# A language-model tower on one core: two attention chunks in float16 parts, and the work around them moved

## The chip, the cores and the metric

The kernel runs on one core of a Trainium2 chip. The metric is the time of one execution on the device, in microseconds (us). Three runs before the change took 340.15 us in the median (339.98 to 341.53). One further execution was profiled; everything that is read from the trace belongs to that one.

## The reference, cut to what matters

There are 16 batches of 1024 tokens with width 64. Everything is float32.

```python
# 1. token MLP (rank-one in the token value), hidden 128
h = tok_mlp(x)                                   # layernorm, exact gelu inside
# 2. attention of each batch with itself, no projections
n = _layernorm(h)                                # over the 64 values of a token
scores = einsum('bnd,bmd->bnm', n, n) / sqrt(64)
h = h + einsum('bnm,bmd->bnd', softmax(scores), n)
# 3. routed feed-forward: each group of 256 tokens goes to one of 16 experts
f = relu(_layernorm(h) @ Wi.T + bi)
for l in range(2):
    f = relu(shared_l(f) + expert_l[route](f) + f)
h = h + f @ Wo.T + bo
```

## The kernel before, in words

**Tiles.** A batch is worked on as a whole. Its tokens lie on the 128 partitions in 8 chunks of 128 tokens. For chunk c of the keys, `scores` (L612 to L625) makes a 128x1024 tile of scores in `ps_s[:, c % 2]` from six float16 matmuls: the normalised tokens are kept as a high and a low float16 part, and the products high by low, low by high and high by high are added up in float32; the two halves of the queries lie in the two row halves of TensorE's array. ScalarE takes the exponential into `probs[:, c]` and sums it on the way (`exps`, L961 to L968). `context` (L699 to L709) multiplies `probs[:, c]`, in float32, with the normalised tokens `xn`, and adds all eight chunks up in `ps_o`; here the two halves of the queries lie in the two column halves of the array. Each float32 matmul leaves two records in the profile.

**Turns.** The batches run through a software pipeline. In turn i the engines work on the attention of batch i, on the rest of the attention of batch i-1, on the inner and first routed layer of batch i-2, on the second routed layer and the output of batch i-3, on the store of batch i-4, and on the normalisation of batches i+1 and i+2. `pipeline` (L285 to L296) writes turns 0 to 3 out, runs turns 4 to 13 in a hardware loop of two turns an iteration, and writes turns 14 and 15 out. Each engine has its own list of the work of a turn, written out by hand, and works it off in order; semaphores tie the lists together. A wait holds up everything behind it on the same engine.

- TensorE (`turn`, L810 to L839): scores(i, 0); context of batch i-1, chunks 4 to 7 (`LATE`); inner(i-2); scores(i, 1); ctx_transposes(i-1); layer2(i-3); scores(i, 2); context of batch i, chunks 0 to 3 (`EARLY`); outer(i-3); scores(i, 3); layer1(i-2). Turns 0 to 2 have a list of their own, `filling_turn` (L782 to L808).
- ScalarE (L1015 to L1036): the exponentials, two chunks at a time, between them the squares for the two layernorms and the relus that empty the PSUM banks `ps_a` and `ps_b`, and `add_bo`.
- VectorE (L1350 to L1387): the float16 parts of the hidden layers (`high1`, `low1`, `high2`, `low2`), centring, the normalisations, `ctx_out` (copies the context from `ps_o` to `ctx_t`), `attended` (divides it by the sums and adds it), `split_y` and `result_turned`.
- GpSimd (L562 to L574): the low parts of the normalised tokens (`low_x`, `low_y`), reciprocal roots, `add_low`, `middle`.
- SyncE's queue (L448 to L468), "SP": `select` gathers the routed weights of a batch, `turned`, `turned_y` and `turned_out` transpose by DMA, `swap` copies two halves, `store` writes the output. In the last turns `select_wide` (L437 to L442) gathers float32 weights for batches 15 and 14, four groups in a row.

**Before the turns** the token MLP runs in steps u of two batches each (`mlp_step` on each engine). Steps 0 and 1 use an input spread on chip (`hidden_expanded`, L644 to L657), the later ones rows that come back from DRAM. The hidden layer lies in `ps_s`, ScalarE applies gelu into `probs`, TensorE projects it (`project`, L627), VectorE or ScalarE adds a bias (`h_t`), TensorE transposes it (`h_transposes`, L636) and VectorE copies it to `h_all` (L1194). `keep_awake` (L583) issues matmuls that nobody reads. VectorE builds the table of expert weights in pieces (`experts_to_table`, L1174) where it has time.

**After the turns** the last batches end in a sequence of their own (L853 to L905 on TensorE). The output of batches 12 to 15 is transposed by TensorE there, not by DMA: that of batch 12 by the call in L835 to L836, read by `result` (L1325, L1394).

## Time and profile before

| | |
|---|---|
| median of three runs | 340.15 us |
| profiled execution | 340.0 us |
| its span, first to last instruction | 337.8 us |
| granted clock of TensorE | 0.999 |
| TensorE busy | 329.6 us, 98% |
| VectorE busy | 266.3 us, 79% |
| ScalarE busy | 254.5 us, 75% |
| GpSimd busy | 155.2 us, 46% |

In the profile PE is TensorE's matmuls, PEld its weight loads, DVE VectorE, ACT ScalarE, POOL GpSimd, and SPq or ACTq a DMA queue's instructions. A line number is one of the kernel. Matmuls overlap, so the mean duration of one says less than the time from one start to the next. A shape such as 128x512 is partitions by elements in each.

### The profile page before, as it was taken

The numbers are of one execution on the slowest core, as the hardware profiler recorded it, in microseconds if no ns is written. First come the engines' busy times: TensorE is split into PE (matmuls) and PEld (weight loads), VectorE is DVE, ScalarE is ACT, GpSimd is POOL, SyncE is SP. The second block draws the span as 40 slices with busy tenths as digits, with TensorE's granted clock in tenths as the row PEclk, the third lists the DMA queues.
The fourth block names the chain that finished last, engine by engine and source line by source line (L and its number), as shares of the span: only waits on it lengthen the run. The fifth ranks groups of instructions, "written<-read, shape, count | busy, mean of one in ns | idle before, by whom it ended". The sixth has DMA issues, their size and how long they took to land.

```text
span 337.8 us, 7329 instructions
## 1 busy us (share of the span) xinstructions
PE 329.6 (98%) x2136; PEld 137.7 (41%) x2136; DVE 266.3 (79%) x471; ACT 254.5 (75%) x496; POOL 155.2 (46%) x163
## 2 busy tenths in 40 slices
PE   6999999999999999999999999999999999999995
PEld 2333432333444344444434344444343434343553
DVE  6989898776777888888888887978788887846553
ACT  1579876677877878787979788787878787777772
POOL 6303320364554556555664647273736374614210
PEclk9999999999999999999999999999999999999999
DMA  4600420235335436353535344445443444534403
GB/s 106 227 17 1 82 45 2 40 84 95 96 65 125 96 83 135 81 116 86 124 93 115 87 112 106 109 93 125 93 112 87 114 100 119 123 108 111 99 0 93
DMA packets 76490, 31.29 MB, mean 93 GB/s; under 512 B 65766, under 2 KB 74216, under 8 KB 76344
## 3 DMA queue, kind: packets, MB, share of 16 engines
q1 hardware_dynamic: 74420, 28.36, 36.2%
q0 software_dynamic: 320, 2.38, 2.0%
q10 hardware_dynamic: 1732, 0.33, 0.4%
q8 instruction: 9, 0.15, 0.2%
q14 instruction: 9, 0.07, 0.1%
HBM read 2.68 MB, written 4.46 MB: 21 GB/s over the span
## 4 chain that ended last, share of the span: by engine, by line
PE 89%; DVE 3%; issue 2%; ACT 2%; SPq 2%; DMA 1%; DVEq 0%; ACTq 0%
PE ps_o L707 32%; PE ps_s L623 25%; PE ps_a L735 3%; PE ps_c L770 3%; PE ps_c L715 3%; PE ps_c L587 2%; PE ps_a L753 2%; PE ps_a L756 2%; PE ps_b L756 2%; PE ps_b L753 2%; PE ps_b L754 2%; PE ps_a L754 2%; PE ps_o L632 2%; PE ps_a L632 1%; ACT probs L947 1%
## 5 line engine op out<-in xcount | busy, mean ns | idle before, releaser
L967 ACT ACTIVATE probs<-ps_s 128x1024 f32<-128x1024 f32 x128 | 130.4, 1035 | 10.8 <-PE ps_s L623 8.3
L707 PE MATMUL ps_o<-probs,xn 128*64 128x512 f32 x512 | 118.0, 599 | 0.0
L623 PE MATMUL ps_s<-lo_hi,hi_lo 64*128 64x512 f16 x256 | 76.7, 378 | 0.0
L623 PE MATMUL ps_s<-hi_lo,lo_hi 64*128 64x512 f16 x256 | 75.8, 378 | 0.0
L527 POOL TENSOR_TENSOR lnstat<-lnstat,minus_half 128x8 f32<-128x8 f32 x31 | 60.6, 1956 | 2.4
L707 PEld LDWEIGHTS ps_o<-probs,xn 128*64 128x64 f32 x512 | 33.5, 136 | 66.7 <-issue 59.5
L1289 DVE SCALAR_TENSOR_TENSOR h_lo<-h,h_hi 128x512 f16<-128x512 f32 x56 | 48.4, 864 | 5.8
L533 POOL TENSOR_TENSOR hl<-xn,hl 128x512 f16<-128x512 f32 x16 | 18.5, 1158 | 67.1 <-DVE hl L1265 67.1
L623 PE MATMUL ps_s<-hi_lo 64*128 64x512 f16 x128 | 48.1, 376 | 0.0
L623 PE MATMUL ps_s<-lo_hi 64*128 64x512 f16 x128 | 48.1, 376 | 0.0
L1284 DVE TENSOR_SCALAR h_hi<-h 128x512 f16<-128x512 f32 x56 | 29.9, 534 | 15.8 <-ACT h L990 15.8
L623 PEld LDWEIGHTS ps_s<-lo_hi,hi_lo 64*128 64x128 f16 x256 | 20.3, 94 | 34.5 <-issue 17.8
L967 ACT ACTIVATION_READ_ACCUMULATOR probs<-ps_s 128x1 f32 x128 | 28.0, 218 | 0.0
L533 POOL TENSOR_TENSOR hl<-yn,hl 128x512 f16<-128x512 f32 x15 | 18.1, 1207 | 21.2 <-DVE hl L1272 21.2
L559 POOL TENSOR_TENSOR h_all<-h_all,y_turned 128x512 f16 (+1 forms) x12 | 16.2, 1350 | 25.3 <-DMA y_turned<-y_part 25.3
L524 POOL TENSOR_TENSOR lnstat<-lnstat,eps_sb 128x8 f32<-128x8 f32 x31 | 10.9, 353 | 34.0 <-DVE lnstat L1253 34.0
L959 ACT ACTIVATE xsq<-h_all 128x512 f32 (+1 forms) x16 | 10.1, 630 | 21.1 <-DVE h_all L1248 21.1
L623 PEld LDWEIGHTS ps_s<-hi_lo,lo_hi 64*128 64x128 f16 x256 | 19.9, 94 | 8.4
L1006 ACT ACTIVATE y_t<-ps_c,bo_sb 128x512 f32<-128x512 f32 x13 | 8.9, 688 | 18.6 <-PE ps_c L770 18.6
L990 ACT ACTIVATE h<-ps_b,wsel 128x256 f32<-128x256 f32 x54 | 22.9, 487 | 0.0
L990 ACT ACTIVATE h<-ps_a,wsel 128x256 f32<-128x256 f32 x54 | 22.4, 470 | 0.0
L947 ACT ACTIVATE probs<-ps_s,ln_b_sb 128x1024 f32<-128x1024 f32 x16 | 16.9, 1110 | 4.2 <-PE ps_s L653 3.7
(213 smaller groups left out, 592.6 us busy)
## 6 DMA issues: line engine op xcount, KB each, us to landing
wsel<-table SPq DMA_DIRECT2D x56, 129.0 KB, 2.0
lo_hi<-hi_lo SPq DMA_DIRECT2D x32, 128.0 KB, 2.3
out_h<-y_out SPq DMA_DIRECT2D x15, 256.0 KB, 2.6
stage<-in_experts POOLq DMA_DIRECT2D x1, 2064.0 KB, 7.8
wide<-stage SPq DMA_DIRECT2D x8, 129.0 KB, 2.0
hi_lo<-hl SPq DMA_TRANSPOSE x16, 3.1
yn_t<-hl SPq DMA_TRANSPOSE x15, 3.1
y_turned<-y_part SPq DMA_TRANSPOSE x12, 3.1
```

The costliest lines, as they stand in the source:

```text
L527: pool.tensor_tensor(lnstat[:, n, 2, :], lnstat[:, n, 1, :], minus_half[:, :], ALU.pow)\
L533: pool.tensor_tensor(x_lo, tiles(x_n), x_hi, ALU.subtract).then_inc(s["lo"], 1)
L559: pool.tensor_tensor(by_half(batch(h_all, b)), by_half(batch(h_all, b)), by_place(1), ALU.add)\
L623: m = pe.matmul(ps_s[:, c % 2, f * HALF:(f + 1) * HALF], keys[f][:, c * P:(c + 1) * P], queries[f][:, f * HALF:(f + 1) * HALF], start=(n = ...
L707: m = pe.matmul(ps_o[f * D:(f + 1) * D, :], xn[:, q, c * D:(c + 1) * D], probs[:, c, f * HALF:(f + 1) * HALF], start=(c == 0), stop=(c == ...
L753: pe.matmul(o, w_hi, hi, start=True, stop=False)
L754: pe.matmul(o, w_rest, hi, start=False, stop=False)
L947: act.activation(probs[:, b % 4, :], ps_s[:, e, :], ACT.Gelu, bias=ln_b_sb[:, :])\
L967: act.activation(probs[:, c, :], ps_s[:, c % 2, :], ACT.Exp, scale=float(D) ** -0.5, accum_out=denom[:, q, c:c + 1]).then_inc(s_exp, 1)
L990: act.activation(dst[:, g * GROUP:(g + 1) * GROUP], group_bank(banks, g), ACT.Relu, bias=wsel32[:, q, g, BIAS + n:BIAS + n + 1], scale=1.0 ...
L1284: dve.tensor_scalar(hi[:, h], src[:, h], H_SCALE, None, ALU.mult).then_inc(done, n)
L1289: dve.scalar_tensor_tensor(lo[:, h], src[:, h], H_SCALE, hi[:, h], ALU.mult, ALU.subtract).then_inc(done, n)
```

## The change

Two of the eight context chunks, 4 and 5, can be multiplied in parts: ScalarE makes a float16 copy of `probs[:, c]` (`probs_high`), VectorE the rest (`probs_low`), and TensorE adds up three float16 products (`context_in_parts`). Batches 1 to 14 do this for chunk 4, the odd ones for chunk 5 too. The chunks 6 and 7 come first in the late context. ScalarE now does `ctx_out`, and its square for layernorm one moves behind `exps(i, 1)`. The buffer `hl` becomes double. In the MLP the banks `ps_b` and `ps_c` are one tensor that serves as a third place for a hidden layer. The wide gathers go two by two into turns 11 to 14, the output of batch 12 goes through the DMA transpose, and turns 10 to 15 are written out.

```diff
+SPLIT_CHUNKS = (4, 5)
+FIRST_SPLIT = 1
+        probs_part = at("probs_part", [P, 2, 2, T], F16, 24 * T)
-        hl = sb("hl", [P, NT, 2 * D], F16)
+        hl = sb("hl", [P, 2, NT, 2 * D], F16)
-        ps_b = ctx.enter_context(nc.psum_tensor("ps_b", [P, HALF], F32))
-        ps_c = ctx.enter_context(nc.psum_tensor("ps_c", [P, HALF], F32))
+        ps_bc = ctx.enter_context(nc.psum_tensor("ps_bc", [P, T], F32))
+        ps_b, ps_c = ps_bc[:, 0:HALF], ps_bc[:, HALF:T]
-        MAIN_LOOP = (4, B - 3, B)
+        MAIN_LOOP = (4, B - 7, B)
+        def hidden_place(b):
+            if b < 2 * EXPANDED:
+                return (ps_s[:, 0, :], ps_s[:, 1, :], ps_bc[:, :], ps_s[:, 0, :])[b]
+            return ps_s[:, b % 2, :]
+        def in_parts(i, q, c):
+            if isinstance(i, int) and (i < FIRST_SPLIT or i == B1):
+                return False
+            return c == SPLIT_CHUNKS[0] or (c == SPLIT_CHUNKS[1] and q == 1)
...
 SyncE, turn:
                 if later:
                     turned(i + 1, 1 - q)
+                if isinstance(i, int) and B - 5 <= i < B1:
+                    n, half = divmod(i - (B - 5), 2)
+                    select_wide(n, B1 - n, (2 * half, 2 * half + 1))   # waits s_out >= 5 * n + 4
                 if later:
                     swap(i + 1, 1 - q)
-                if isinstance(i, int) and i == B1:
-                    select_wide(0, B1)
...
-                if isinstance(i, int) and i == B2:
-                    select_wide(1, B2)
...
             pipeline(sp, turn, *MAIN_LOOP)
+            turned_out(B - 4)
 GpSimd:
             pipeline(pool, turn, *MAIN_LOOP)
+            add_low(B - 4)
 TensorE, mlp_step:
+                if u == 0:
+                    hidden_expanded(0, (0, 1))
+                    pe.wait_ge(s_gw_rows, 2)
+                    hidden_expanded(1, (0,))
                 if u == 1:
-                    project(1, 0)
+                    wait(pe, s_gelu, 1)
+                    hidden_expanded(1, (1,))
...
-                if u == 0:
-                    keep_awake(4, ps_c[:, :])
                 if u >= 2:
                     for e in range(2):
-                        if u > 2 or e == 1:
-                            h_transposes(u, e)
+                        h_transposes(u, e)
...
                 if 1 <= u <= STEPS:
                     for e in range(2):
-                        if u > 1 or e == 1:
-                            project(u, e)
-                if u == 1:
-                    h_transposes(2, 0)
-                    keep_awake(2, ps_c[:, :])
+                        project(u, e)
 TensorE, context and turns:
+            LATE = (6, 7) + SPLIT_CHUNKS
+            def context_in_parts(i, q, c, last):
+                place = SPLIT_CHUNKS.index(c)
+                wait(pe, s_p_lo[place], i - FIRST_SPLIT + 1)
+                for n, (x_part, p_part) in enumerate(((0, 0), (1, 0), (0, 1))):
+                    for f in range(2):
+                        m = pe.matmul(ps_o[f * D:(f + 1) * D, :], hl[:, q, c, x_part * D:(x_part + 1) * D],
+                                      probs_part[:, place, p_part, f * HALF:(f + 1) * HALF],
+                                      start=False, stop=(last and n == 2))
+                m.then_inc(s_pv, 1)
             def ctx_transposes(b):
+                if isinstance(b, int) and b == 0:
+                    pe.wait_ge(s_h, B)
                 wait(pe, s_ctx, b + 1)
-                wait(pe, s_out if isinstance(b, int) and b == B1 else s_y, b - 2)
+                wait(pe, s_y, b - 2)
...
-                context(i - 1, 1 - q, (4, 5))
+                late = LATE if i == 2 else tuple(sorted(LATE))
+                context(i - 1, 1 - q, late[0:2])
                 scores(i, q, 0)
-                context(i - 1, 1 - q, (6, 7))
+                context(i - 1, 1 - q, late[2:4])
...
-                if isinstance(i, int) and i == B1:
-                    y_transposes(B - 4, ps_c)
 ScalarE:
-                    wait(act, s_pv, 8 * (i - 1) + c + 1)
+                    wait(act, s_pv, 8 * (i - 1) + (c + 1 if c < NT // 2 else NT))
+            def ctx_out(b):
+                wait(act, s_pv, 8 * (b + 1))
+                wait(act, s_ctxt, b)
+                act.activation(ctx_t[:, :], ps_o[:, :], ACT.Identity).then_inc(s_ctx, 1)
+            def probs_high(i, n):
+                c = SPLIT_CHUNKS[n]
+                wait(act, s_exp, 8 * i + c + 1)
+                act.activation(probs_part[:, n, 0, :], probs[:, c, :], ACT.Identity).then_inc(s_p_hi[n], n + 1)
 ScalarE, turn:
                     exps(i, q, 0)
-                if has(2) and not begun:
-                    square(n1, xsq, i + 2)
+                if has(-1):
+                    ctx_out(i - 1)
                 if has(-2):
                     inner_relus(i - 2)
                 if has(0):
                     exps(i, q, 1)
+                if has(2) and not begun:
+                    square(n1, xsq, i + 2)
...
                     exps(i, q, 2)
+                if has(0) and in_parts(i, q, SPLIT_CHUNKS[0]):
+                    probs_high(i, 0)
                 if has(-3):
                     add_bo(i - 3, ps_c[:, :])
                 if has(0):
                     exps(i, q, 3)
+                if has(0) and in_parts(i, q, SPLIT_CHUNKS[1]):
+                    probs_high(i, 1)
 VectorE:
             experts_to_table(0)
+            experts_to_table(CHUNK)          # was in mlp_step(1)
...
             def norm_x(b, q):
+                wait(dve, s_pv, 8 * (b - 1))
...
+            def probs_low(i, n):
+                wait(dve, s_p_hi[n], i - FIRST_SPLIT + 1)
+                dve.tensor_tensor(probs_part[:, n, 1, :], probs[:, SPLIT_CHUNKS[n], :], probs_part[:, n, 0, :], ALU.subtract)\
+                   .then_inc(s_p_lo[n], n + 1)
 VectorE, turn:
-                if has(-1):
-                    ctx_out(i - 1)
...
+                if has(2) and not begun:
+                    squares(0, n1, i + 2, xsq)
                 if has(-4):
                     result_turned(i - 4, q)
-                if has(2) and not begun:
-                    squares(0, n1, i + 2, xsq)
...
                     norm_y(i - 1)
-                if has(-3) and not (isinstance(i, int) and i == B1):
+                if has(0) and in_parts(i, q, SPLIT_CHUNKS[0]):
+                    probs_low(i, 0)
+                if has(-3):
                     split_y(i - 3)
+                if has(0) and in_parts(i, q, SPLIT_CHUNKS[1]):
+                    probs_low(i, 1)
                 if isinstance(i, int) and i == 1:
                     route_and_inner()
 VectorE, after the turns:
-            result(B - 4, Q2, ps_c[:, :], batch(h_all, B - 4))
-            ctx_out(B1)
             attended(B1, Q1)
+            result_turned(B - 4, Q2)
             squares(1, n2, B1, ysq)
```

ScalarE's list after the turns begins with `ctx_out(B1)`, ahead of `inner_relus(B2)`.

## Rows read from the trace of the kernel before

**Rows 1.** The page's first and fourth parts: busy times, and the chain that ended last.
```profile
PE 329.6 (98%) x2136; PEld 137.7 (41%) x2136; DVE 266.3 (79%) x471; ACT 254.5 (75%) x496; POOL 155.2 (46%) x163
...
PE ps_o L707 32%; PE ps_s L623 25%; PE ps_a L735 3%; PE ps_c L770 3%; PE ps_c L715 3%; PE ps_c L587 2%; PE ps_a L753 2%; PE ps_a L756 2%; PE ps_b L756 2%; PE ps_b L753 2%; PE ps_b L754 2%; PE ps_a L754 2%; PE ps_o L632 2%; PE ps_a L632 1%; ACT probs L947 1%
```
**Rows 2.** Busy time by stretch: from:to, length, each engine, clock, DMA share, GB/s.
```profile
22.00:47.00 25.00, 24.38 (x150) 9.97 (x148) 23.15 (x40) 22.20 (x29) 6.53 (x8) 1.00 0.21 44
...
103.07:120.66 17.59, 17.59 (x120) 7.36 (x122) 15.01 (x24) 14.09 (x30) 8.68 (x8) 1.00 0.40 95
120.66:138.25 17.59, 17.59 (x120) 7.37 (x122) 14.66 (x25) 14.24 (x30) 10.54 (x10) 1.00 0.50 114
138.25:156.02 17.77, 17.76 (x120) 7.31 (x122) 15.24 (x24) 13.97 (x30) 9.31 (x10) 1.00 0.41 98
```
**Rows 3.** The chain in order of time, a steady turn: start, length, what.
```profile
154.62 1.40 PE ps_s L623 x12
156.02 3.58 PE ps_o L707 x16
...
172.21 1.40 PE ps_s L623 x12
```
**Rows 4.** Groups of instructions by form: count, busy, mean ns, idle before.
```profile
L967 ACT ACTIVATE probs<-ps_s 128x1024 f32<-128x1024 f32 x128 | 130.4, 1035 | 10.8 <-PE ps_s L623 8.3 <-issue 1.2
...
L1336 DVE COPY ctx_t<-ps_o 128x512 f32<-128x512 f32 x16 | 11.0, 687 | 6.4 <-PE ps_o L707 6.3
...
L1348 DVE TENSOR_TENSOR h_all<-h_all,ctx_n 128x512 f32 x10 | 6.9, 693 | 1.5
...
L959 ACT ACTIVATE xsq<-h_all 128x512 f32 x10 | 6.3, 630 | 19.9 <-DVE h_all L1248 19.9
```
**Rows 5.** Timeline of a steady turn that starts at 154.55: start, length, engine, line.
```profile
152.84 1.27 POOL L533 TENSOR_TENSOR hl<-yn,hl 128x512 f16<-128x512 f32 x1 [1.42 <-DVE hl L1272]
153.13 1.53 DVE L1312 SCALAR_TENSOR_TENSOR y_part<-y_part,y_t 128x512 f16<-128x512 f16 x1
...
154.20 1.25 SPq L414 DMA_TRANSPOSE yn_t<-hl  x1
...
155.40 0.86 ACT L990 ACTIVATE h<-ps_b,wsel 128x256 f32<-128x256 f32 x2
...
160.18 0.63 ACT L959 ACTIVATE xsq<-h_all 128x512 f32 x1 [1.92 <-DVE h_all L1248]
...
169.44 0.69 ACT L1006 ACTIVATE y_t<-ps_c,bo_sb 128x512 f32<-128x512 f32 x1 [1.35 <-PE ps_c L770]
```
**Rows 6.** Timeline of the MLP's first steps.
```profile
18.91 2.12 ACT L947 ACTIVATE probs<-ps_s,ln_b_sb 128x1024 f32<-128x1024 f32 x2 [1.57 <-PE ps_s L653]
...
23.21 0.75 DVE L1201 TENSOR_SCALAR h_t<-ps_o,b_sb 128x512 f32<-128x512 f32 x1 [0.33 <-PE ps_o L632]
```
**Rows 7.** Timeline around the start of turn 2 (68.28).
```profile
68.28 1.94 PE L707 MATMUL ps_o<-probs,xn 128*64 128x512 f32 x8
...
73.42 0.39 PE L735 MATMUL ps_a<-yn_t,wi_part 64*128 64x512 f16 x1
...
68.76 1.01 ACT L967 ACTIVATE probs<-ps_s 128x1024 f32<-128x1024 f32 x1
...
70.41 0.29 DVE L1239 SCALAR_TENSOR_TENSOR wi_part<-wi_sb,wi_part 128x128 f16<-128x128 f32 x1
```
**Rows 8.** Timeline of turn 15 and what stands ahead of it on SP's queue.
```profile
300.86 0.39 PE L735 MATMUL ps_a<-yn_t,wi_part 64*128 64x512 f16 x1 [0.17 <-DMA yn_t<-hl]
...
312.04 0.66 PE L777 MATMUL ps_c<-ident,y_t 128*128 128x128 f32 x4
...
292.72 4.81 SPq L442 DMA_DIRECT2D wide<-stage  x4
```

More of the change, by code:

```diff
@@ L22 @@
+import itertools
 import math
@@ L244, in tower @@
         s_pv = sem("s_pv")
+        s_p_hi = [sem(f"s_p_hi{n}") for n in range(2)]
+        s_p_lo = [sem(f"s_p_lo{n}") for n in range(2)]
         s_ctx = sem("s_ctx")
@@ L650, in hidden_expanded @@
                 for t, (w_part, x_part, v) in enumerate(terms):
-                    for quad in range(QUADS):
-                        e, f = quad // 2, quad % 2
-                        m = pe.matmul(ps_s[:, e, f * HALF:(f + 1) * HALF], w_rows[rows(quad), w_part, v, :],
+                    for e, f in itertools.product(batches, range(2)):
+                        quad = 2 * e + f
+                        m = pe.matmul(hidden_place(2 * u + e)[:, f * HALF:(f + 1) * HALF], w_rows[rows(quad), w_part, v, :],
                                       rows_x[rows(quad), u, 2 * x_part + v, :, :].rearrange("p j f -> p (j f)"),
@@ L704, in context @@
                         wait(pe, s_ctx, i)
+                    last = c == (NT - 1 if isinstance(i, int) and i == 0 else LATE[-1])
+                    if in_parts(i, q, c):
+                        context_in_parts(i, q, c, last)
+                        continue
                     wait(pe, s_exp, 8 * i + c + 1)
@@ L1001, in add_bo @@
                 wait(act, s_wo, b + 1)
-                if isinstance(b, int) and b >= B3:
-                    wait(act, s_ytt, b - B3 + 1)
+                if isinstance(b, int) and b > B3:
+                    wait(act, s_ytt, b - B3)
                 else:
@@ L1046, in wide_bias @@
                 return wide[n][:, g, 2 * H + layer:2 * H + layer + 1]
+            ctx_out(B1)
             inner_relus(B2)
@@ L1215, in mlp_step @@
                 if u == 1:
-                    experts_to_table(CHUNK)
                     wait(dve, s_w2, 2)
```

35 lines of the change are left out of this document (13 added, 22 removed).

## The prediction

> **What bounds the kernel now.** I read the engines' busy times first: TensorE is busy for 329.6 of 337.8 us [rows 1], and the chain of waits lies on TensorE for 89% of the span, 32% of it in the context matmuls of L707 and 25% in the scores of L623 [rows 1]. Then the stretches: in a steady turn of 17.59 us TensorE is busy for all of it, VectorE for 15.01, ScalarE for 14.09, GpSimd for 8.68 us, at the full clock [rows 2]. So what is cut from TensorE in a turn is gained, as long as the other engines, which work in order and have 2.6 and 3.5 us left, keep up. In the chain two chunks of scores (12 matmuls of float16) take 1.40 us and four context chunks in float32 (16 records) 3.58 us, and scores(i, 0) comes again after 172.21 - 154.62 = 17.59 us [rows 3]. Per chunk that is 0.645 us for three float16 pairs (1.40 has 0.11 of change-over in it) and 0.86 us for float32 (0.43 for each of its two pairs of records, 3.44 in 8, with 0.14 at the end).
>
> **1. Chunks in parts.** A chunk in parts has six float16 matmuls, three pairs beside each other in the two column halves. No row shows float16 in column halves. Lower end: the row-half pairs of scores, 0.215 us a pair, 0.645 a chunk. Upper end: no overlap, 0.43 a pair, 1.29 a chunk. I take 0.645: in L707 float32 pairs do overlap in column halves, at 0.43 us for 512 columns of 4 bytes, which is as many bytes a microsecond as float16 at 0.215. A chunk in parts so saves 0.215 us (at the upper end it costs 0.43). Batches 1 to 14: seven odd ones with two chunks, seven even ones with one, 21 chunks: **-4.5 us**. Batch 0 and 15 stay as they are. A turn after an odd batch becomes 17.16 us, one after an even batch 17.38, a pair 34.55.
> The Trainium skill, "TensorE: Matmul & The Clock Gate", Part 3 ("Measured speedup vs the span model"), gives 2.38 times for three column tiles of 512 columns, not 3. By that ratio (an estimate) a pair would take 0.27 us, a chunk 0.81, and this term would be -1.1 us. The same section puts column tiles within 5 ns of row tiles, and the row pairs of this trace keep the full factor of 2; no row shows float16 in column halves.
>
> **2. ScalarE.** Added in each turn: ctx_out, taken from VectorE, 0.68 us busy as the 128x512 PSUM reads next to it (VectorE's own took 0.687 [rows 4]), and one or two probs_high of 128x1024 from SBUF. Their price is not in the trace: the same size from PSUM takes 1.035, half the size from SBUF 0.630 [rows 4]. Bounds 0.95 to 1.26; I take 1.0. Two turns: 28.3 + 1.4 + 3.0 = 32.7 of 34.55 us. It fits, with 0.9 us a turn for waits, so the order matters. I walk the turn from its scores(i, 0) at 0. ScalarE's relus1 of the turn before ran until 1.7 [rows 5], its exps until 3.7, then it sat idle 1.92 us until xsq at 5.63 [rows 5]. ctx_out now waits there for the context matmuls: they end at 4.4 (4.6), so it starts at 4.6 (4.85), and the inner relus behind it, whose matmuls end 0.65 later, at 5.4 (5.6), no later than before. xsq now comes behind exps(i, 1), which then start at 6.8 against 7.3. Chunk 3's exp is done at 8.8; TensorE asks for it at 9.15 (9.37). Then xsq and ysq 1.1, relus2 1.4, exps(i, 2) 2.0 bring it to 13.8 or, if ysq waits for VectorE, 14.2; probs_high(0) fills most of the 1.35 idle us ahead of y_t [rows 5]; y_t 14.8 to 15.6, exps(i, 3) to 17.6. TensorE asks for that last exp for chunk 1 of the next turn, at 17.8 to 18.0. **Margin 0.2 to 0.4 us, the thinnest of all.** probs_high(1), in odd turns, comes behind it; relus1 then ends at 2.7 of the next turn instead of 1.7, exps at 4.9, and the idle stretch is gone but nothing is late.
>
> **3. VectorE.** It loses ctx_out, 0.69, and gains probs_low of 128x1024 with two SBUF operands. For 512 columns such an operation takes 0.693 [rows 4]; y_out's of 256 columns takes 0.42, so 512 more columns cost 0.54: 1.24 us at the lower end. Upper end: L1312 takes 1.53 beside GpSimd's L533 [rows 5], and 2.2 times 0.69 would make it 2.7. I take 1.3: the collision is already paid by split_y at this place, and moves. Two turns: 29.7 - 1.4 + 3.9 = 32.2 us of 34.55. Chunk 5's low part waits for probs_high(1), 1.3 us into the next turn, and is done by 3.1; TensorE asks for it at 1.40 + 2 x 0.86 + 0.645 = 3.76, which is what the order 6, 7, 4, 5 buys. high2/low2 follow it and are done by 6.1; layer2 asks at 7.1. norm_x runs 1.4 us later than before and its transposes and swaps end about 16, scores ask at 17.2.
> The Trainium skill, "SBUF — State Buffer", says that VectorE with two SBUF inputs and a GpSimd operation that reads SBUF hold a shared port pair in turn, for the whole instruction. The 1.53 us fit it. By it probs_low(0), starting right behind the cast, would keep GpSimd's low_y back by its 1.2 us.
> Worked out from rows: low_y ran at 152.84, beside the split [rows 5]; behind probs_low it ends at 17.8 to 18.2, turned_y issues and lands 3.1 us later, 21.0 to 21.4; inner asks at 21.9. Margin 0.5 to 0.9; it was 2.2.
>
> **4. The start.** In turn u=1 ScalarE waited 1.57 us for hidden(1) [rows 6], since ps_s was taken. With ps_bc as a third place batch 2's scores of the MLP are done (15.1 + 1.3) ahead of gelu 1's end, and batch 3's at 17.65. The gelus run to 19.5 instead of 21.0. VectorE meanwhile does experts_to_table(CHUNK), 1.96 us, ahead of h_t(0), until 19.0; h_t(0) goes from 17.6 to 19.0, h_t(1) stays near 19.7, and the h_t of u=2, which starts VectorE's dense stretch, waits for: hidden at 19.9, two transposes, project until 21.85. It starts at 22.05 against 23.21 [rows 6]. From there to 47 us VectorE is busy 23.15 of 25 us [rows 2], with no idle time before it from 23.9 to 41, so the shift stays: **-1.15 us** (bounds 0 and -1.5, the gelus' gain). Six fillers of keep_awake go; real matmuls stand where they stood, and the granted clock is full in every slice of the page, so I charge nothing; if it fell, the MLP's start would lose about 1 us.
>
> **5. Turn 2.** Here context(1, (6, 7)) comes first, ahead of scores(2, 0). TensorE is there at 68.28, but chunk 7's exp starts at 68.76 [rows 7] and is done at 69.78. It ends at 70.7 instead of 70.16: **+0.6 us**. Behind the wait of probs_low(1, 1) for ScalarE (c7, then probs_high until 70.7, low until 71.95) VectorE holds route_and_inner, which was done at 70.70 [rows 7] and needs 2.4 us: now 74.3. inner(0) waits for it (s_wi). It started at 73.42 [rows 7], would start near 73.4 again: **+0.9 us**. Both are on TensorE's path, and nothing behind takes them back. centre and norm_x(3) are 1.4 us late and select(0) 1.2, TensorE by about the same.
>
> **6. The end.** In turn 15 inner(13) waited for yn_t, whose transpose stood behind the four gathers of L442 (4.81 us on SP's queue [rows 8]): it started at 300.86 instead of 300.60, **-0.26 us**. y_transposes(12), at 312.04 [rows 8], leave TensorE: **-0.5 us**. The gathers now stand two by two in turns 11 to 14, between turned and swap, where SP waits 3.1 us for the transpose anyway; two take 2.4. Without that cover a swap would be 2.4 us late, with about 3 us of margin. Batch 12 now goes split, transposed by DMA, add_low, result_turned: landed near 318, done before VectorE's turn at 320.6; its 0.77 us takes the place of the idle 0.70 before the last squares, +0.1. ctx_out and inner relus change engines and keep their time. Six turns instead of two behind the loop: three fewer iterations, and a pair of turns was 0.18 us longer now and then (138.25 to 156.02 is 17.77), -0.3. hl in two buffers, the new waits on s_pv and s_y, result_turned behind squares: nothing, each is met long before.
>
> **Sum.** -4.5 - 1.15 + 1.5 - 0.76 - 0.2 = -5.1 us, and +0.6 for margins of 0.2 to 0.5 us in three places over twelve turns, some of which will be missed: -4.5. The profiled execution has 340.0 us (337.8 span and 2.2 around it), the median is 340.15: **335.6 us**, its own range 333.4 to 337.9.
>
> **Rivals.**
> *The other engines take the gain back.* ScalarE's ring (ctx_out to the last exp, 12.8 us, and TensorE's 4.2 from there to the end of the context) makes 17.05 by my walk. At 0.4 us more it sets a turn of 17.5, and the 4.5 us are gone. For it: a ScalarE at 95%; against: both idle stretches are where the new work goes. 340.15 - 1.15 + 1.5 - 0.96 = 339.5 us. 22%.
> *VectorE becomes the bound (slower).* Two turns hold 28.3 + 3X us and about 1.3 of waits. With X over 1.64 it passes TensorE's 34.55, with X over 1.9 the old 35.2. At X = 2.2, in the upper half of the bounds, a turn takes 18.1: 12 x 0.5 = 6 us more, less 0.6: 345.5 us. For it: the 1.53 of L1312; against: its collision is a move, not an addition. 10%.
> *Float16 pairs don't overlap in column halves.* +9.0 instead of -4.5 us: 349. 4%.
> *All margins hold and more idle goes*, 333.5 us. 4%.
> The forecast has 60%. About 0.5% (1.7 us) is what a measurement tells from no change: faster than 338.4 is the forecast, the last rival and a quarter of the first, 0.70; the rest of the first is 0.16; slower 0.14. The range reaches from 333.4 to 341.0, into the first rival's losses; the slow ones are left out.
>
> **What would show it.** Two steady turns at 34.55 us; the context of odd batches at 3.58 - 0.43 = 3.15 us in the chain, with 0.215 between pairs; ScalarE's wait ahead of ctx_out 0 to 1 us, none of TensorE on probs; VectorE's h_t of u=2 near 22.0; a wait of inner(0) for wi_part near 73.5 and of L707 for the exps near 68.5; probs_low at 1.3 us. It is wrong if TensorE waits on ScalarE at the second scores of a turn, on yn_t at inner or on h2_lo at layer2, in every turn; or if a float16 pair takes over 0.3 us.

## The result, and the profile after

The changed kernel takes 338.99 us (median of 7 runs, 337.42 to 339.67), the kernel before 340.37 in the same comparisons (7 runs, 339.98 to 341.78): a ratio of 0.9935, 95% interval 0.9907 to 0.9964. It is 1.4 us faster where 4.5 were forecast. The time lies inside the range that was given, but the gain is a third of the forecast one. The profiled execution has a span of 337.7 us and 339.67 us in all, at the slow end of these runs; before it was 337.8 and 340.0.

The page of the kernel after: busy times, the code-loading queues, and the chain that ended last ([rows 1] before).
```profile
PE 325.0 (96%) x2168; PEld 138.8 (41%) x2168; DVE 280.4 (83%) x479; ACT 282.5 (84%) x533; POOL 167.2 (50%) x164
...
q8 instruction: 13, 0.21, 0.3%
q14 instruction: 15, 0.12, 0.1%
...
PE 30%; SPq 14%; POOL 11%; issue 10%; DMA 8%; DVE 5%; ACT 1%; DVEq 0%; POOLq 0%; ACTq 0%
PE ps_o L728 9%; PE ps_s L644 8%; DMA y_turned<-y_part 7%; SPq L448 5%; SPq L449 5%; POOL hl L553 5%; POOL lnstat L547 4%; SPq L433 3%; PE ps_a L770 1%; POOL h_all L579 1%; DVE probs_part L1388 1%; PE ps_bc L750 1%; PE ps_bc L805 1%; PE ps_o L739 1%; PE ps_s L879 1%
```
TensorE is busy for 4.6 us less. That isn't the parts alone: in the first experiment below, without any part, it is busy for 327.8 us, 1.8 less than before. But the chain has left it: 30% of the span on TensorE instead of 89%. From 103.5 to 261.9 us no instruction of TensorE is on the chain at all; it runs over SP's queue, GpSimd and one transfer, y_turned<-y_part, above all. An engine that is busy for 96% of the span can still follow another's beat: each time it waits a few tenths, and what it saved goes there.

The longer pieces of the chain of the kernel after in order of time, one trip round and the starts of the next two: start, length, what.
```profile
154.06 2.08 POOL hl L553
156.21 1.25 SPq L433
157.60 0.70 SPq L448
158.70 0.54 SPq L449
160.03 0.51 SPq L449
161.31 0.49 SPq L449
162.59 0.49 SPq L449
163.21 3.21 DMA y_turned<-y_part
166.67 1.09 issue
168.03 1.65 POOL lnstat L547
169.68 1.39 issue
171.12 2.08 POOL hl L553
...
189.03 2.08 POOL hl L553
```
This is a closed ring, from GpSimd's low_y (L553) to the next turn's: SP issues the transpose yn_t (turned_y, L433), behind it the four gathers of select (L448, L449), and only then the transpose y_turned (turned_out, L441). That lands 3.21 us later, GpSimd adds it (add_low) and takes the next rstd (L547), VectorE makes yn from it, and low_y follows. Two trips round take 189.03 - 154.06 = 34.97 us. TensorE's two turns would take 34.55. The 34.97 by themselves don't say who sets the beat, since every engine repeats its work at that distance (scores: 189.43 - 154.45 = 34.98). What says it is that the chain stays in the ring with no piece of TensorE in between, and the experiments that shorten or cut the ring.

Turns 7 and 8 of the kernel after by stretch (columns as in [rows 2]), and its groups of instructions by form (columns as in [rows 4]).
```profile
154.45:172.19 17.74, 17.56 (x121) 7.35 (x122) 14.98 (x26) 16.39 (x33) 10.84 (x10) 1.00 0.46 107
172.19:189.43 17.24, 17.23 (x123) 7.48 (x123) 16.05 (x25) 15.66 (x33) 10.13 (x10) 1.00 0.44 103
```
```profile
L1013 ACT ACTIVATE probs_part<-probs 128x1024 f16<-128x1024 f32 x21 | 22.7, 1083 | 0.0
...
L1388 DVE TENSOR_TENSOR probs_part<-probs,probs_part 128x1024 f16<-128x1024 f32 x21 | 25.6, 1220 | 2.3 <-ACT probs_part L1013 2.3
...
L553 POOL TENSOR_TENSOR hl<-yn,hl 128x512 f16<-128x512 f32 x15 | 30.3, 2017 | 20.8 <-DVE hl L1324 20.8
...
L1362 DVE TENSOR_SCALAR y_part<-y_t 128x512 f16<-128x512 f32 x13 | 17.0, 1307 | 0.0
```
None of the other engines is full: ScalarE at most for 16.39 of 17.74 us, VectorE at most for 16.05 of 17.24. The two new operations cost what was estimated (1.08 and 1.22 us, for 1.0 and 1.3). What grew is an old one: low_y, from 1.27 us or less [rows 5] to 2.02.

The same turn as in [rows 5], in the kernel after (it starts at 154.45 here).
```profile
152.74 0.69 DVE L1309 TENSOR_TENSOR yn<-h_all,lnstat 128x512 f32<-128x512 f32 x1 [0.34 <-POOL lnstat L547]
153.56 0.43 DVE L1324 CAST hl<-yn 128x512 f16<-128x512 f32 x1
153.90 1.22 DVE L1388 TENSOR_TENSOR probs_part<-probs,probs_part 128x1024 f16<-128x1024 f32 x1
155.03 1.38 DVE L1362 TENSOR_SCALAR y_part<-y_t 128x512 f16<-128x512 f32 x1
...
154.06 2.07 POOL L553 TENSOR_TENSOR hl<-yn,hl 128x512 f16<-128x512 f32 x1 [1.42 <-DVE hl L1324]
```
low_y is let go 0.16 us after probs_low has begun and ends 2.07 us later. Before, the split began after low_y and was the one held back (1.53 us). The next VectorE operation is long here too (L1362, 1.38 us), so VectorE pays as before, and GpSimd pays 0.8 us on top.

The turns, from one scores(i, 0) to the next (the number is the i of the turn that begins there; turn 0 is the first), from the first matmul of each in the traces; a turn of float32 alone takes 17.59, with one chunk in parts 17.38, with two 17.17:
```
turn              0     1     2     3     4     5     6     7     8     9    10    11    12    13    14
before        14.10 13.66 13.86 17.59 17.59 17.59 17.77 17.59 17.59 17.59 17.77 17.59 17.77 17.59 17.59
after         14.10 14.44 15.20 17.38 17.17 17.38 17.24 17.74 17.24 17.74 17.24 19.87 17.66 17.44 17.17
```
Turns 3, 4 and 5 reach what the parts allow. Then turns 7 and 9 are 0.36 late and turns 6, 8 and 10 0.07, and turn 11, which starts at 224.41, is 2.5 us late. Over eleven turns, from scores(4, 0) to scores(15, 0), the kernel after takes 193.90 us; the kernel before took 194.03 for the like stretch. Six turns of 17.17 and five of 17.38 would be 189.92: 3.98 us were lost, and so all of the 3.65 us that 17 chunks in parts take off there.

How the ring reaches TensorE in turn 7 can be followed through turns 5 and 6, beside the kernel with probs_low behind the split (below): at the end of turn 5 yn waits for the root on GpSimd and starts 0.34 us later in the turn, `attended` adds its sum 0.46 us later, ScalarE waits 1.26 us for it ahead of ysq instead of 0.80, and its last exps come 0.46 later, which the second chunk of scores(7, 0) needs.

Turn 11 in the kernel after: SP's queue, and TensorE's two waits.
```profile
226.94 1.25 SPq L433 DMA_TRANSPOSE yn_t<-hl  x1
229.41 4.56 SPq L449 DMA_DIRECT2D wsel<-table  x4
234.10 1.30 SPq L441 DMA_TRANSPOSE y_turned<-y_part  x1
235.53 2.48 SPq L419 DMA_TRANSPOSE hi_lo<-hl  x1
239.35 1.71 SPq L462 DMA_DIRECT2D wide<-stage  x2
241.10 0.59 SPq L425 DMA_DIRECT2D lo_hi<-hi_lo  x1
...
230.05 0.39 PE L770 MATMUL ps_a<-yn_t,wi_part 64*128 64x512 f16 x1 [0.53 <-DMA yn_t<-hl]
...
244.28 0.37 PE L644 MATMUL ps_s<-lo_hi,hi_lo 64*128 64x512 f16 x1 [1.56 <-issue]
```
The ring's lateness has reached SP's queue: inner waits for yn_t, and scores(12, 0) for its lo_hi, whose swap stands behind the two added gathers (1.71 us) and two transposes that took 4.73 and 4.40 us from issue to landing instead of 3.1.

The kernel after around turn 2 ([rows 7] before), and the start of the MLP on VectorE ([rows 6] before).
```profile
68.05 2.08 PE L728 MATMUL ps_o<-probs,xn 128*64 128x512 f32 x8 [0.56 <-ACT probs L1001]
...
71.47 1.49 PE L739 MATMUL ps_o<-probs_part,hl 128*64 128x512 f16 x12
73.64 0.39 PE L770 MATMUL ps_a<-yn_t,wi_part 64*128 64x512 f16 x1 [0.69 <-DVE wi_part L1291]
...
85.27 0.37 PE L644 MATMUL ps_s<-lo_hi,hi_lo 64*128 64x512 f16 x1 [0.97 <-issue]
...
22.35 0.75 DVE L1254 TENSOR_SCALAR h_t<-ps_o,b_sb 128x512 f32<-128x512 f32 x1 [0.33 <-PE ps_o L653]
```
Both forecast waits are there (0.56 and 0.69 us in the rows), and a third that wasn't forecast: scores(3, 0) waits about a microsecond for its swap.

### The profile page after: what moved, and what is told of

It reads as the page before. It is cut to its first block, busy times and chain, and to the rows that moved or that the text cites. A ratio compares the mean times of both kernels' runs of the same rounds, so it can differ in the third digit from the quotient of the medians.

```text
span 337.7 us, 7193 instructions
## 1 busy us (share of the span) xinstructions
PE 325.0 (96%) x2168; PEld 138.8 (41%) x2168; DVE 280.4 (83%) x479; ACT 282.5 (84%) x533; POOL 167.2 (50%) x164
## 3 DMA queue, kind: packets, MB, share of 16 engines
q0 software_dynamic: 320, 2.38, 1.9%
## 4 chain that ended last, share of the span: by engine, by line
PE 30%; SPq 14%; POOL 11%; issue 10%; DMA 8%; DVE 5%; ACT 1%; DVEq 0%; POOLq 0%; ACTq 0%
PE ps_o L728 9%; PE ps_s L644 8%; DMA y_turned<-y_part 7%; SPq L448 5%; SPq L449 5%; POOL hl L553 5%; POOL lnstat L547 4%; SPq L433 3%; PE ps_a L770 1%; POOL h_all L579 1%; DVE probs_part L1388 1%; PE ps_bc L750 1%; PE ps_bc L805 1%; PE ps_o L739 1%; PE ps_s L879 1%
## 5 line engine op out<-in xcount | busy, mean ns | idle before, releaser
L728 PE MATMUL ps_o<-probs,xn 128*64 128x512 f32 x428 | 101.1, 601 | 0.6 <-ACT probs L1001 0.6
L547 POOL TENSOR_TENSOR lnstat<-lnstat,minus_half 128x8 f32<-128x8 f32 x31 | 60.1, 1938 | 2.4
L728 PEld LDWEIGHTS ps_o<-probs,xn 128*64 128x64 f32 x428 | 27.4, 136 | 52.9 <-issue 49.3
L1341 DVE SCALAR_TENSOR_TENSOR h_lo<-h,h_hi 128x512 f16<-128x512 f32 x56 | 42.1, 751 | 5.8
L553 POOL TENSOR_TENSOR hl<-xn,hl 128x512 f16<-128x512 f32 x16 | 18.6, 1159 | 52.9 <-DVE hl L1317 52.9
L553 POOL TENSOR_TENSOR hl<-yn,hl 128x512 f16<-128x512 f32 x15 | 30.3, 2017 | 20.8 <-DVE hl L1324 20.8
L579 POOL TENSOR_TENSOR h_all<-h_all,y_turned 128x512 f32<-128x512 f32 (+1 forms) x13 | 16.8, 1293 | 40.6 <-DMA y_turned<-y_part 40.6
L1001 ACT ACTIVATION_READ_ACCUMULATOR probs<-ps_s 128x1 f32 x128 | 29.1, 227 | 0.0
L1388 DVE TENSOR_TENSOR probs_part<-probs,probs_part 128x1024 f16<-128x1024 f32 x21 | 25.6, 1220 | 2.3 <-ACT probs_part L1013 2.3
L1035 ACT ACTIVATE h<-ps_bc,wsel 128x256 f32<-128x256 f32 x54 | 23.3, 503 | 0.0
L1013 ACT ACTIVATE probs_part<-probs 128x1024 f16<-128x1024 f32 x21 | 22.7, 1083 | 0.0
L1309 DVE TENSOR_TENSOR yn<-h_all,lnstat 128x512 f32<-128x512 f32 x15 | 10.4, 692 | 12.3 <-POOL lnstat L547 12.3
```

The lines of the kernel that those rows point to most:

```text
L547: pool.tensor_tensor(lnstat[:, n, 2, :], lnstat[:, n, 1, :], minus_half[:, :], ALU.pow)\
L553: pool.tensor_tensor(x_lo, tiles(x_n), x_hi, ALU.subtract).then_inc(s["lo"], 1)
L579: pool.tensor_tensor(by_half(batch(h_all, b)), by_half(batch(h_all, b)), by_place(1), ALU.add)\
L728: m = pe.matmul(ps_o[f * D:(f + 1) * D, :], xn[:, q, c * D:(c + 1) * D], probs[:, c, f * HALF:(f + 1) * HALF], start=(c == 0), stop=last)
L1001: act.activation(probs[:, c, :], ps_s[:, c % 2, :], ACT.Exp, scale=float(D) ** -0.5, accum_out=denom[:, q, c:c + 1]).then_inc(s_exp, 1)
L1013: act.activation(probs_part[:, n, 0, :], probs[:, c, :], ACT.Identity).then_inc(s_p_hi[n], n + 1)
```

## The experiments

Each is the changed kernel with the edit shown; the last five start from another version, which is named. The kernel before ran beside each (medians 340.37 to 340.56). Times are medians with their extremes.

**No chunk in parts.** What do the parts bring, with all the rest of the change in place?
```diff
-            if isinstance(i, int) and (i < FIRST_SPLIT or i == B1):
-                return False
+            return False
             return c == SPLIT_CHUNKS[0] or (c == SPLIT_CHUNKS[1] and q == 1)
```


> The changed kernel with all ten-odd moves kept, but no chunk in parts (no probs_high, no probs_low, all context chunks float32). My theory: the parts give back 0.215 us a chunk in 21 chunks = 4.5 us of TensorE, and cost as much again in waits that they cause, so without them TensorE's steady turn is 17.59 us in every turn, with no wait on ScalarE for the second scores of a turn; the start is 0.9 us earlier and turn 15 about 0.9 us shorter, as in the changed kernel, and the total is 338.0 to 339.0 us, the same as with the parts within 0.5 us. Rival 1 (the waits have nothing to do with the parts: the moved ctx_out, the gathers and the written-out turns cause them): turn 11 stays near 19.8 + 0.2 us and the total is over 341. Rival 2 (the moves give more than I read): below 337.5.

338.13 us (338.08 to 338.19), ratio 0.9932 (0.9919 to 0.9945). Every turn from turn 3 on takes 17.59. Its group of low_y:
```profile
L552 POOL TENSOR_TENSOR hl<-yn,hl 128x512 f16<-128x512 f32 x15 | 18.3, 1220 | 20.8 <-DVE hl L1323 20.8
```
Without any part the kernel is no slower than with 21 (338.13 against 338.99), so as it was put in, the idea in the change's title brings nothing. The 2.3 us against before come from its other edits. The chain has no long stretch without TensorE any more, and no wait at a second chunk: both come with the parts. low_y is back at 1.22.

**Wide gathers behind the swap.** How much of the long turn is theirs?
```diff
+                if later:
+                    swap(i + 1, 1 - q)
                 if isinstance(i, int) and B - 5 <= i < B1:
...
                     select_wide(n, B1 - n, (2 * half, 2 * half + 1))
-                if later:
-                    swap(i + 1, 1 - q)
```


> The changed kernel with the two wide gathers of turns 11 to 14 issued behind swap instead of ahead of it. In the trace of the changed kernel turn 11 took 19.87 us instead of 17.38: its scores(12, 0) waited for lo_hi, whose swap was issued 1.7 us behind the gathers and a transpose that itself took 3.8 us. Theory: the gathers ahead of swap are 1.7 us of it, so turn 11 comes to 18.1 to 18.3 us, turn 12 to 17.2, total 1.7 to 2.2 us less: 336.8 to 337.3 us. Rival (the SP queue was late anyway, by the transposes that land in 4.7 instead of 3.1 us while code is loaded for the written-out turns): turn 11 gains under 0.5 us.

337.92 us (336.38 to 340.92), 0.9926 (0.9897 to 0.9955). These times overlap with those of the changed kernel (337.42 to 339.67), so the reading rests on the trace: the long turn shrinks from 19.87 to 18.56, by 1.3 us for two gathers of 1.71, less than the 1.7 expected; the rest of it stays, and so do the waits in the turns before. A multiplier, not the cause.

**The long loop and late wide gathers again**, four and four in turns 14 and 15.
```diff
-        MAIN_LOOP = (4, B - 7, B)
+        MAIN_LOOP = (4, B - 3, B)
...
+                if isinstance(i, int) and i == B1:
+                    select_wide(0, B1, range(NG))
...
+                if isinstance(i, int) and i == B2:
+                    select_wide(1, B2, range(NG))
```


> The changed kernel with turns 4 to 13 in the hardware loop again and the eight wide gathers four by four in turns 14 and 15 as before the change; everything else is kept, parts included. Rival of code loading: the late landings of y_turned in turns 10 and 11 (4.7 us instead of 3.1) go back to 3.1 us, and turns 10 to 13 take 17.2 to 17.7 us. Theory of gathers alone: landings of 4.7 us remain somewhere in turns 10 to 12, the time of turn 11 falls by the 1.7 us of the gathers. Either way turn 15 loses the 0.26 us again and the total is 336.5 to 338 us; the landing times tell the two apart.

340.46 us (338.73 to 342.22), 1.0001 (0.9983 to 1.002): a miss, slower than both theories said. The long turn is gone (17.74) and no transpose lands late in turns 10 to 13. But the alternation now goes on to the end, second chunk 0.34 late in turns 7, 9, 11 and 13; and the stretch from scores(15, 0) to the end is 3.05 us longer than in the kernel after (44.20 against 41.15). The trace has most of it: inner(13) waits 1.12 us in turn 15, behind the four wide gathers, and after the turns inner(14) waits again:
```profile
317.38 0.39 PE L771 MATMUL ps_a<-yn_t,wi_part 64*128 64x512 f16 x1 [1.25 <-DMA yn_t<-hl]
```
The chain leads up to this wait through the same ring: select's four gathers until 303.3, y_turned<-y_part, which took 4.70 us to land, add_low, the root, low_y, yn_t. Some 0.7 us are left open. The experiment shows that the small waits need neither the added gathers nor the written-out turns 10 to 13.

**probs_low behind the split.** The ring's own test: one VectorE item trades places with its neighbour, nothing is added or taken.
```diff
-                if has(0) and in_parts(i, q, SPLIT_CHUNKS[0]):
-                    probs_low(i, 0)
                 if has(-3):
                     split_y(i - 3)
+                if has(0) and in_parts(i, q, SPLIT_CHUNKS[0]):
+                    probs_low(i, 0)
```


> The changed kernel with probs_low(i, 0) behind split_y(i - 3) instead of ahead of it. In the changed kernel GpSimd's low_y takes 2.07 us instead of 1.2 because it starts beside probs_low and is held back by it; behind it come the transpose of yn, the four gathers, the transpose of y and add_low, a ring through four engines and queues. Theory: with split_y first low_y is held back less, 1.2 to 1.6 us, and the ring gets 0.5 to 0.8 us of room; the waits of scores' second chunk in turns 7 and 9 (0.34 us each) and of inner for yn_t in turn 11 (0.6) shrink or go: 0.5 to 1.5 us less in all, 337.5 to 338.5 us. Rival (ScalarE's own list is what is late in turns 7 and 9, not the ring): these two waits stay at 0.34 us.

336.34 us (336.03 to 336.57), 0.9878 (0.9863 to 0.9893): 2.65 us less than the changed kernel, where at most 1.5 were expected. All turns from turn 3 on are 17.38 or 17.17, but turn 12, 17.80 for 17.17, where the swap still stands behind the gathers and two transposes landed late (4.55 and 4.03 us). The turn of [rows 5] in this kernel:
```profile
153.88 1.53 DVE L1364 SCALAR_TENSOR_TENSOR y_part<-y_part,y_t 128x512 f16<-128x512 f16 x1
155.33 1.22 DVE L1388 TENSOR_TENSOR probs_part<-probs,probs_part 128x1024 f16<-128x1024 f32 x1
...
153.59 1.27 POOL L553 TENSOR_TENSOR hl<-yn,hl 128x512 f16<-128x512 f32 x1 [1.42 <-DVE hl L1324]
```
low_y is back at 1.27 and the split pays with 1.53, as before the change. Of the 3.0 us that the long turn and the next one had lost (19.87 and 17.66), 0.6 are left: a queue that is on time takes most of the gathers and of the late landings for nothing. The rival, that ScalarE's own list was full, falls; its work is the same here.

**turned_out ahead of the gathers.** The same ring cut at another place, with probs_low left where it was.
```diff
-                if has(-2):
-                    select(i - 2, q)
                 if has(-4):
                     turned_out(i - 4)
+                if has(-2):
+                    select(i - 2, q)
```


> The changed kernel with SyncE's turned_out(i - 4) ahead of select(i - 2) in each turn; probs_low(0) stays where it holds low_y back. Theory (a ring add_low, root, yn, low_y, turned_y, four gathers, turned_out, landing, add_low of 17.5 us sets the steady turn; TensorE's own 17.28 us doesn't): this takes the gathers, 4.4 us, out of the ring, so turns 7 to 10 go to 17.38 and 17.17 us with low_y still at 2.07 us; total 336.5 to 338 us. Rival (what counts is VectorE's order itself, the 2.07 us of low_y on the way to inner, or split_y late by probs_low): chunk 1 of turns 7 and 9 still waits 0.34 us.

336.8 us (336.73 to 337.48), 0.9895 (0.988 to 0.9911). (Not shown: two more semaphore increments of SP, which keep the order.) low_y is as slow as in the changed kernel:
```profile
L555 POOL TENSOR_TENSOR hl<-yn,hl 128x512 f16<-128x512 f32 x15 | 30.1, 2009 | 20.9 <-DVE hl L1326 20.9
```
and yet the waits at the second chunk are gone, since the ring no longer contains four gathers. What remains are some 0.2 us in four turns, in two of them ahead of inner, where yn_t is late: the margin there, used up. So it is the ring that costs, and not the 0.8 us of low_y by themselves: cutting it here gives 2.2 of the 2.65 us.

**A short low part.** Is it the length of probs_low or its mere presence there?
```diff
+                w = GROUP if n == 0 else T
                 wait(dve, s_p_hi[n], i - FIRST_SPLIT + 1)
...
-dve.tensor_tensor(probs_part[:, n, 1, :], probs[:, SPLIT_CHUNKS[n], :], probs_part[:, n, 0, :], ALU.subtract)
+dve.tensor_tensor(probs_part[:, n, 1, 0:w], probs[:, SPLIT_CHUNKS[n], 0:w], probs_part[:, n, 0, 0:w], ALU.subtract)
```
(The low part's other 768 columns are set to zero once, so this kernel leaves out three quarters of that product.)

> The changed kernel in its own order, but probs_low of chunk 4 covers 256 of the 1024 columns (the rest of the low part is zero, so the computation leaves out that part of the product); chunk 5's is whole. probs_low(0) goes from 1.22 to about 0.42 us. Theory (GpSimd is held back for as long as this VectorE instruction runs): low_y falls from 2.07 to about 1.3 us, the waits in turns 7 and 9 go, total 336 to 337 us as with split_y first. Rival (low_y is slow beside any VectorE work behind the cast, or ScalarE's 1.08 us are what is late): low_y stays near 2 us, or it falls and the 0.34 us of turns 7 and 9 stay.

335.95 us (335.52 to 336.17), 0.9866 (0.9851 to 0.9881), every turn from turn 3 on at its own length (one is 0.07 over). Its groups:
```profile
L553 POOL TENSOR_TENSOR hl<-yn,hl 128x512 f16<-128x512 f32 x15 | 19.1, 1276 | 20.9 <-DVE hl L1324 20.9
...
L1389 DVE TENSOR_TENSOR probs_part<-probs,probs_part 128x256 f16<-128x256 f32 x14 | 5.8, 418 | 0.0
```
The place is the same, the operation 0.42 us instead of 1.22, and low_y is 0.74 us shorter. In both kernels low_y ends 1.0 us after the VectorE operation beside it, so GpSimd was held until that one had ended.

**probs_low behind the split, and batch 1 in float32** with its chunks in order, for the waits ahead of scores(3, 0). It starts from the kernel with probs_low behind the split.
```diff
-FIRST_SPLIT = 1
+FIRST_SPLIT = 2
...
-                    last = c == (NT - 1 if isinstance(i, int) and i == 0 else LATE[-1])
+                    last = c == (NT - 1 if isinstance(i, int) and i < 2 else LATE[-1])
...
-                late = LATE if i == 2 else tuple(sorted(LATE))
+                late = tuple(sorted(LATE))
```


> The version with probs_low(0) behind split_y (336.34 us), and batch 1 left in float32 with its chunks in the order 4 to 7 again (first batch in parts: 2). Batch 1's parts save 0.43 us and, by the turn table, cost 0.78 at the start of turn 2 (waiting for the exps of chunks 6 and 7), 0.69 at inner(0) (waiting for wi_part, made behind probs_low(1, 1)) and 1.0 at scores(3, 0) (waiting for lo_hi). Theory: scores(3, 0) starts at 83.8 instead of 85.5 us, total 334.7 to 335.1 us. Rival (the late swap of turn 2 has another cause, the code load at 78.6 us that makes its transpose 3.9 us long also without parts): 0.5 us or more of the 1.0 stays, total 335.3 us or more.

334.12 us (333.74 to 334.9), 0.9814 (0.9799 to 0.9829). Another 2.2 us, 0.6 below the lower end expected: turn 1 takes 13.66 us, turn 2 14.15 (before 13.86, so 0.29 of its wait are left). Two turns of it by stretch:
```profile
135.40:152.57 17.17, 17.17 (x124) 7.49 (x124) 15.99 (x26) 16.05 (x33) 10.73 (x9) 1.00 0.46 107
152.57:169.95 17.38, 17.38 (x122) 7.39 (x122) 15.48 (x25) 15.99 (x33) 11.21 (x11) 1.00 0.45 106
```
34.55 us for the pair, the figure of the prediction to the last digit, with ScalarE at 32.04 and VectorE at 31.48 us in it. From scores(4, 0) to scores(15, 0) it takes 189.92 us, where the kernel without any part takes 193.49: 0.21 us a chunk. The parts work.

**All repairs together**: the kernel just shown, wide gathers behind the swap, turned_out ahead of select (the three diffs above).

> All four repairs: probs_low(0) behind split_y, batch 1 in float32, wide gathers behind swap, turned_out ahead of select. Theory: what is left of waits in turn 12 (0.6 us, swap behind the gathers and a long landing) goes too; every turn from 3 on at 17.17 or 17.38 us, total 334.2 to 334.8 us. Rival (select behind turned_out makes wsel late for layer1, or the swap late for the scores): a new wait of TensorE at layer1 or scores(i + 1, 0) shows in every turn, over 336 us.

333.79 us (333.73 to 334.57), 0.9805 (0.9791 to 0.9819). The best version, but the last two repairs add nothing that can be told from none: once the ring has room, they have nothing to mend.

**Two chunks in parts in every batch** from 2 to 14, from the kernel of 334.12 us (probs_low behind the split, batch 1 in float32). Not shown: the semaphores of probs_high and probs_low then go up by one for either chunk.
```diff
-            return c == SPLIT_CHUNKS[0] or (c == SPLIT_CHUNKS[1] and q == 1)
+            return c in SPLIT_CHUNKS
```


> The best simple version (split_y first, first batch in parts 2; 334.12 us) with both chunks in parts in every batch from 2 to 14. TensorE's own turn becomes 17.17 us in every turn, 7 x 0.215 = 1.5 us less: 332.6 us if nothing else is late. Theory (the margins of ScalarE and VectorE are nearly used up): ScalarE has 8 x 1.0 of exps, two probs_high of 1.08 at a pitch of 0.99 and the rest, 16.9 us of 17.17, VectorE 16.1 and its waits; the ring from ctx_out to the second scores of the next turn doesn't hold probs_high(1), but relus1, the exps and ctx_out behind it slip by 1.0 us in every turn with no easier turn between, and TensorE waits 0.1 to 0.5 us in each: 333 to 337 us. Rival (there is still room): 332.6 us, all turns 17.17.

338.08 us (337.57 to 338.79), 0.9927 (0.9915 to 0.994), 4.0 slower than with one and two by turns. Its longest waits of weight loads (in total, times, longest):
```profile
PEld ps_s L644 <- ACT probs L1001: 22.9, 36, 0.8
```
Turns 3 and 4 are 17.17, turns 6 to 13 then 17.6 to 18.3, with the second chunk 0.34 late in turns 6 to 9. Direction as expected, the size not: I had 337 at worst. So it is right that the change leaves out one chunk in every other batch.

**ctx_out back on VectorE**, and with it xsq ahead of the inner relus, both as before the change; from the kernel of 334.12 us.
```diff
-                if has(-1):
-                    ctx_out(i - 1)
+                if has(2) and not begun:
+                    square(n1, xsq, i + 2)
...
-                act.activation(ctx_t[:, :], ps_o[:, :], ACT.Identity).then_inc(s_ctx, 1)
+                dve.tensor_copy(ctx_t[:, :], ps_o[:, :]).then_inc(s_ctx, 1)
```


> The same version with ctx_out on VectorE and xsq ahead of the inner relus, as before the change (parts kept). It asks whether the move to ScalarE was needed. VectorE gets 0.69 us a turn more: two turns 31.1 + 1.4 = 32.5 of 34.55 us, less its waits. Theory (VectorE is the engine with the long serial list to low_y and yn, so it can't take it): norm_x, attended and yn are 0.6 us later, the ring through low_y and SyncE is 0.6 us later, TensorE waits for yn_t or the swap in some turns: 335 to 338 us. Rival (the move is not needed): all turns as without it, 334 us.

343.96 us (343.88 to 344.16), 1.0106 (1.0091 to 1.012), slower than before and 6 us over the upper end of what I expected. Turns of 17.8 and 19.0 alternate, by these waits of TensorE (in total, times, longest):
```profile
PE ps_bc L750 <- DVE ctx_t L1386: 4.1, 5, 0.9
PE ps_a L788 <- ACT h L1017: 4.0, 8, 0.7
```
A turn of it shows the chain:
```profile
156.99 1.22 DVE L1380 TENSOR_TENSOR probs_part<-probs,probs_part 128x1024 f16<-128x1024 f32 x1
...
162.57 0.68 DVE L1386 COPY ctx_t<-ps_o 128x512 f32<-128x512 f32 x1
...
162.78 0.63 ACT L993 ACTIVATE xsq<-h_all 128x512 f32 x1 [2.24 <-DVE h_all L1292]
163.31 0.67 ACT L1017 ACTIVATE h<-ps_a,bi_sb 128x512 f32<-128x512 f32 x1
```
VectorE's list is late by probs_low, centre and the copy come late with it, ScalarE stands 2.24 us ahead of xsq, and the inner relus, which layer2 needs, stand behind. The two moves together (they weren't taken apart) are worth 9.8 us once the parts are there. I had priced them as work, not as order.

**The old start of the MLP**: hidden layers, fillers and the table as in the kernel before; from the kernel of 334.12 us.
```diff
-                if u == 0:
-                    hidden_expanded(0, (0, 1))
-                    pe.wait_ge(s_gw_rows, 2)
-                    hidden_expanded(1, (0,))
-                if u == 1:
-                    wait(pe, s_gelu, 1)
-                    hidden_expanded(1, (1,))
...
+                if u < EXPANDED:
+                    hidden_expanded(u)
```


> The same version with the MLP's first steps as before the change (hidden layers in ps_s alone, the fillers of keep_awake, experts_to_table(CHUNK) in step 1). Theory: the spare PSUM place is worth what the turn table shows, scores(0, 0) at 41.5 instead of 42.4 us, and nothing behind takes it back: total 0.9 us more, 335.0 us. Rival (VectorE or GpSimd at the start of the turns is the bound and eats it): 0.3 us or less.

335.21 us (334.45 to 337.26), 0.9856 (0.9833 to 0.9879). scores(0, 0) starts at 42.88 instead of 41.55, 1.3 us later; 1.1 us remain at the end.

## Why the prediction was right and wrong, step by step

*Step 1, the parts, right.* TensorE's saving is 0.21 us a chunk (0.215 forecast), and float16 pairs in the two column halves overlap fully: 1.49 us of record for twelve matmuls (four of float32 take 1.03), and turns of exactly 17.38 and 17.17. By the ratio of 2.38 for three column tiles, which the Trainium skill gives ("TensorE: Matmul & The Clock Gate", Part 3, "Measured speedup vs the span model"), a turn with two chunks would have taken 17.49, an estimate. The traces don't bear that out for these pairs.

*Step 2, ScalarE, right.* probs_high took 1.08 for 1.0, and it fits: 32.04 us of 34.55, with no wait on it in steady turns of the kernel with the ring repaired. The margin that was called "the thinnest of all" held there. In the changed kernel it is where the wait shows (second chunk, 0.34), and that is what the first rival described, at 339.5 us and nearly the time that came out. But its mechanism was wrong: probs_low's place alone makes the wait come and go, with ScalarE's work unchanged.

*Step 3, VectorE, this is the step that failed.* Its sizes were right (1.22 us; two turns at 31.5 of 34.55), and so was the mechanism: low_y was held back by 0.8 us. The Trainium skill, "SBUF — State Buffer", section "SBUF: two separate sides", has VectorE with two SBUF inputs and a GpSimd operation that reads SBUF exclude each other for a whole instruction; the trace agrees (low_y 2.02 us, 1.28 when the VectorE operation is 0.42 long). What failed is the check behind "Margin 0.5 to 0.9; it was 2.2". I followed low_y forward to inner and stopped there. The same instruction also lies on a closed ring with no such margin, and there the length of the whole ring counts against TensorE's pair of turns, which the change makes shorter. 34.97 us passed from one low_y to the next but one, against 34.55. The sentence "the collision is already paid by split_y at this place, and moves" was the first error: L1362 still pays (1.38), and GpSimd now pays too. Price: 2.65 us by the exchange of the two items.

*Step 5, turn 2, half right.* The two waits were forecast at 0.6 and 0.9 and came as 0.78 (14.44 for 13.66) and 0.69. Missing was what follows from my own sentence that norm_x(3) is 1.4 us late: the swap for scores(3, 0) is late too, about 1.0 us. From scores(0, 0) to scores(3, 0) the kernel before takes 41.62 us and the kernel after 43.74 (85.27 - 41.53), though 0.43 us of parts are saved there: the three waits cost 2.5 us, where 1.5 were in the sum. With batch 1 in float32 the stretch takes 41.92.

*Step 6, wide gathers in SP's wait for the transpose: wrong with a late queue.* They cost 1.3 us in one turn of the changed kernel. With probs_low behind the split 0.6 us were lost there, together with two late landings; with the short low part, where turns 1 and 2 are as late as in the changed kernel, and with batch 1 in float32 it was nothing. The rest of the step stood: turn 15, from scores(15, 0) to the context behind its last layer, takes 17.37 against 18.31, 0.94 less. Chunk 4 of batch 14 in parts is 0.21 of that, and 0.73 are left for my 0.76.

*Step 4, the start: right with a smaller size.* -0.86 in the profiled pair, -1.1 in its own experiment (335.21 against 334.12, whose times overlap), for -1.15; h_t of u=2 at 22.35 for the 22.05 forecast, 23.21 before. The clock stayed full in every slice.

*The sum.* -4.5 for the parts stood; the 0.6 us for "margins of 0.2 to 0.5 us in three places over twelve turns, some of which will be missed" was the term that was mis-sized: 4.0 us were lost between scores(4, 0) and scores(15, 0), and 1.0 more than forecast ahead of turn 3. (Both figures are those of the profiled execution, 0.7 us over the median.) A lump for misses has no mechanism in it, and so hid the one place where turn after turn misses. With the ring repaired and turn 2 relieved the kernel takes 334.12, and 336.34 with the ring alone: around the forecast of 335.6.

*Open.* All transposes that took over 3.6 us to land coincide with packets on the code-loading queues (13 and 15 in the kernel after, 9 and 9 before), at 218, 236 and 78 us for instance. Over the 13 traces of this case that is 32 of 32, while of the 539 that landed sooner 111 met such a packet and 428 none. In the kernel with the long loop there are no such packets from 136 to 288 us, and no late landing in turns 10 to 13. So every late landing had a packet beside it, but most transposes that met one were not late, and no experiment changed the loads alone.

## What to carry to other kernels

An instruction that gets longer is to be walked round every closed ring that it lies on, through queues and transfers, until the same instruction of the next turn; a margin at its next consumer says nothing about that. The faster the bounding engine becomes, the closer such rings are: compare each ring's length with the new turn, not with the old. And where VectorE and GpSimd meet on two SBUF operands, the order of two VectorE items decides which of them pays; let it be the one that isn't on a ring.

## What the hardware showed that was not expected

- GpSimd's 128x512 operation took 2.07 us beside a VectorE operation of 1.22 begun 0.16 us earlier, and 1.28 beside one of 0.42; the VectorE operation behind took 1.38 instead of 0.42. Both sides paid.
- A transpose of y_turned that lands after 3.1 to 3.3 us in most turns took 4.68 and 4.73 in two neighbouring turns, each with a code-loading packet in flight.
- With the six fillers of the old start (the last experiment) and without them (the kernel after) the granted clock was 1.00 from 10 to 47 us, while TensorE was busy for 14.42 and 14.86 of the first 15 us of that stretch.
